# Group norm and a 3x3 sign convolution: all images in pairs, weights first, and a last group in three phases

### What does this kernel compute?

```python
def _gn(v, G=32, eps=1e-05):
    B_, C_, H_, W_ = v.shape
    g = v.reshape(B_, G, C_ // G, H_, W_)
    m = jnp.mean(g, axis=(2, 3, 4), keepdims=True)
    s = jnp.var(g, axis=(2, 3, 4), keepdims=True)
    return ((g - m) / jnp.sqrt(s + eps)).reshape(v.shape)

# x: [32, 64, 56, 56] f32, W: [64, 64, 3, 3] f32
bw = jnp.sign(W)          # forward value of clip(W) + stop_gradient(sign(W) - clip(W))
y = conv_general_dilated(_gn(x), bw, (1, 1), ((1, 1), (1, 1)), NCHW / OIHW)
out = x + y
```

### What does the change do?

All 32 images go in pairs, so there are 16 pairs, 32 groups, and no halves, pads or exchange of statistics between them. ScalarE asks for the weights ahead of everything else on its queue and makes their sign in one instruction; SyncE asks for all images. Pair 0 comes in three transfers of 32, 16 and 8 rows, the others in two of 32 and 24; four pairs are asked for at the start, and pair k + 4 in the turn of pair k. For the first chunk of pair 0 VectorE writes part of `hi`, and `xnorm` and `lo`. The warm-up has 16 rounds in place of 8. The last group is cut into phases of 14, 8 and 6 rows, the third in banks of the group before it.

```diff
-HEAD, TAIL = 3, 1
+AHEAD = 4
+WARM_UP = 16
...
+    NP = B // 2
+    LAST = 2 * NP - 1
+    phases = []
+    for e in range(2 * NP):
+        first = 28 * (e % 2)
+        here = 2 * (e % 2)
+        if e < LAST:
+            cuts = [(first, 7, here), (first + 14, 7, here + 1)]
+        else:
+            cuts = [(first, 7, here), (first + 14, 4, here + 1), (first + 22, 3, (here + 2) % 4)]
+        phases += [Phase(e // 2, e, row, n, bank, 4 + bank) for row, n, bank in cuts]
...
+    def pieces(k):
+
+        return [(0, 32), (32, 48), (48, 56)] if k == 0 else [(0, 32), (32, 56)]
...
+            for k in range(AHEAD):
+                for n in range(len(pieces(k))):
+                    start_load(sp, k, n)
...
+            for k in range(NP):
+                new = k + AHEAD
+                if XRING <= new < NP:
+
+                    sp.wait_ge(stored[new % XRING], 64 * (new // XRING))
+                if new < NP:
+                    start_load(sp, new, 0)
+                wait_added(2 * k)
+                store(k, 0, 14)
+                store(k, 14, 28)
+                if new < NP:
+                    start_load(sp, new, 1)
+                if 2 * k + 1 < LAST:
+                    wait_added(2 * k + 1)
+                    store(k, 28, 42)
+                    store(k, 42, 56)
+            for n, p in enumerate(phases[phases_before(LAST):]):
+                sp.wait_ge(home_done, LAST + 1 + n)
+                sp.wait_ge(away_done, 2 * (aways_before(LAST) + 1 + n))
+                store(NP - 1, p.first, p.first + 2 * p.rows)
...
-            pool.wait_ge(w_loaded, 16)
-            nc.gpsimd.tensor_scalar(w_pos[:], w_raw[:], 0.0, -1.0, ALU.is_gt, ALU.add).then_inc(w_step, 1)
-            nc.gpsimd.tensor_scalar(w_raw[:], w_raw[:], 0.0, 0.0, ALU.is_ge, ALU.add).then_inc(w_step, 1)
-            pool.wait_ge(w_step, 2)
-            nc.gpsimd.tensor_tensor(w_sign[:], w_raw[:], w_pos[:], ALU.add).then_inc(w_step, 1)
...
         def _(act):
-            start_load(act, 0, 1)
-            start_load(act, 0, 3)
             act.dma_start(w_raw[:], w.rearrange("o c h w -> o (c h w)")).then_inc(w_loaded, 16)
             act.wait_ge(eps_ready, 1)
             nc.scalar.activation(warm[:], eps[:], ACT.Sqrt, bias=eps[:])
+            act.wait_ge(w_loaded, 16)
+            nc.scalar.sign(w_sign[:], w_raw[:]).then_inc(w_signed, 1)
...
+                if (k, c) == (0, 0):
+                    b = SHARED
...
                 for c in range(len(chunks(k))):
-                    if c == 0:
-                        hi(k, c)
-                        if k >= EARLY:
-                            normalise(k, c)
-                    else:
+                    hi(k, c)
+                    if (k, c) != (0, 0):
                         normalise(k, c)
-                        hi(k, c)
-                if k + 1 < NU:
+                if k + 1 < NP:
                     deviation(k + 1)
-            move_away(NU - 2, units[NU - 2].parts - 1)
+            move_away(LAST - 2)
...
+            def pair_stats(k):
+                s = k % XRING
+                for n in range(NSTAT):
+                    a, b = n * STAT, (n + 1) * STAT
+                    if n == 0:
+                        dve.wait_ge(loaded[s][0], landed(k))
+                    if n == 4:
+                        dve.wait_ge(loaded[s][1], landed(k))
+                    if n == 6 and k == 0:
+                        dve.wait_ge(loaded_third, 16)
+                    nc.vector.bn_stats(stats[:, n, :], xbuf[:, s, a:b]).then_inc(blocks_ready, 1)
+
...
+            def early_chunk():
+
                 a, b = chunks(0)[0]
+                dve.wait_ge(coef_ready, 2)
+                nc.vector.tensor_scalar(at(halves[:, 0, 0, :], SHARED, b), at(xbuf[:, 0, :], SHARED, b),
+                                        coef[:, 0, 0:1], coef[:, 0, 1:2], ALU.mult, ALU.add).then_inc(hi_early, 1)
+                nc.vector.tensor_scalar(at(xnorm[:, 0, :], a, b), at(xbuf[:, 0, :], a, b),
+                                        coef[:, 0, 0:1], coef[:, 0, 1:2], ALU.mult, ALU.add).then_inc(xnorm_early, 1)
+                dve.wait_ge(hi_early, 1)
+                dve.wait_ge(hi_ready, 1)
                 dve.wait_ge(xnorm_early, 1)
-                dve.wait_ge(hi_ready, 1)
                 nc.vector.tensor_tensor(at(halves[:, 0, 1, :], a, b), at(xnorm[:, 0, :], a, b),
                                         at(halves[:, 0, 0, :], a, b), ALU.subtract).then_inc(lo_early, 1)
...
+            def add_phase(p, n):
+
+                size = p.rows * W
+                dve.wait_ge(conv_done, phases_before(LAST) + n + 1)
+                rows = at(xbuf[:, p.pair % XRING, :], p.first, p.first + p.rows)
+                nc.vector.scalar_tensor_tensor(rows, psum[:, p.home, 0:size], 1.0 / SCALE, rows,
                                                ALU.mult, ALU.add).then_inc(home_done, 1)
-                rows = blocks_of(k, 0, True)[:, j]
+                rows = at(xbuf[:, p.pair % XRING, :], p.first + p.rows, p.first + 2 * p.rows)
                 for here, there in ((LOW, HIGH), (HIGH, LOW)):
-                    nc.vector.scalar_tensor_tensor(rows[here], psum[there, 4 + bank, 0:BN], 1.0 / SCALE, rows[here],
+                    nc.vector.scalar_tensor_tensor(rows[here], psum[there, p.away, 0:size], 1.0 / SCALE, rows[here],
                                                    ALU.mult, ALU.add).then_inc(away_done, 1)
...
+            for k in range(2):
+                pair_stats(k)
+                coefficients(k)
+                if k == 0:
+                    early_chunk()
+            for k in range(NP):
 
                 if k >= 1:
-                    add_home(k - 1, units[k - 1].parts - 1)
-                if k + 2 < NU:
-                    unit_stats(k + 2, range(len(stat_blocks(k + 2))))
-                if not u.split:
-                    add_home(k, 0)
-                    add_away(k, 0)
-                if k + 2 < NU:
+                    add_home(2 * k - 1)
+                if 1 <= k < NP - 2:
+                    pair_stats(k + 2)
+                add_home(2 * k)
+                add_away(2 * k)
+                if k == 0:
+                    pair_stats(2)
+                if k < NP - 2:
                     coefficients(k + 2)
-            for j in range(2):
-                add_phase(NU - 1, j)
+            for n, p in enumerate(phases[phases_before(LAST):]):
+                add_phase(p, n)
...
+            for p in phases:
+                k, e = p.pair, p.group
+                end = p.first + 2 * p.rows
+                c = next(n for n, (a, b) in enumerate(chunks(k)) if min(end, H - 1) < b)
+
+                tiles = [(LOW, LOW, p.first, p.home), (HIGH, HIGH, p.first, p.home),
+                         (LOW, HIGH, p.first + p.rows, p.away), (HIGH, LOW, p.first + p.rows, p.away)]
                 for half in range(2):
                     if half == 0:
                         pe.wait_ge(hi_ready, chunks_before(k) + c + 1)
-                        if j == 0 and e >= 2:
-                            pe.wait_ge(home_done, homes_before(e - 1))
-                            if by_scalar(e - 2):
-                                pe.wait_ge(move_done, 2 * moves_before(e - 1))
+                        if (k, c) == (0, 0):
+                            pe.wait_ge(hi_early, 1)
+
+                        old = e - 1 if p.home // 2 != e % 2 else e - 2
+                        if old >= 0:
+                            pe.wait_ge(home_done, old + 1)
+                            if by_scalar(old):
+                                pe.wait_ge(move_done, 2 * moves_before(old + 1))
                             else:
-                                pe.wait_ge(away_done, away_before(e - 1))
-                    elif (k, c) == (0, 0):
-                        pe.wait_ge(lo_early, 1)
+                                pe.wait_ge(away_done, 2 * aways_before(old + 1))
                     else:
-                        pe.wait_ge(lo_ready, chunks_before(k) + c)
+                        wait_lower(k, c)
                     for n, t in enumerate(ORDER):
                         dy, dx = t // KW - 1, t % KW - 1
                         left, right = max(0, -dx), min(W, W - dx)
                         for lanes, cols, first, b in tiles:
-                            above, below = u.inside(lanes)
-                            r0, r1 = max(first, above - dy), min(first + BR, below - dy)
-                            outs = psum[cols, b, 0:BN].rearrange("p (h w) -> p h w", w=W)
+                            r0, r1 = max(first, -dy), min(first + p.rows, H - dy)
```

More of the change, by code:

```diff
@@ L20 @@
 NRING = 2
-WARM_UP = 8
-HEAD, TAIL = 3, 1
+AHEAD = 4
+WARM_UP = 16
 LOW, HIGH, ALL = slice(0, 64), slice(64, 128), slice(0, 128)
 @dataclass(frozen=True)
[L28 to L48, removed]
+class Phase:
+    pair: int
+    group: int
+    first: int
+    rows: int
+    home: int
+    away: int
```

(115 more changed lines are left out.)

106 lines of the change are left out of this document (25 added, 81 removed).

### Where does the old version spend its time?

The page is one execution under the profiler, slowest core; times in us unless marked ns, Lnnn a source line. Parts: engine busy times, 40 slices in busy tenths (PEclk is TensorE's granted clock), DMA queues, the critical chain, the costliest instruction groups (busy, mean ns, idle before and its releaser), DMA issues.

```text
span 222.1 us, 10135 instructions
## 1 busy us (share of the span) xinstructions
PE 196.0 (88%) x4658; PEld 177.4 (80%) x4658; DVE 159.7 (72%) x336; ACT 140.7 (63%) x130; POOL 139.5 (63%) x69
## 2 busy tenths in 40 slices
PE   0049887989998999999999999999999999999990
PEld 0036576877887999999899999989898989899980
DVE  2509999769988677777677888878787777493443
ACT  2015568998959568493939495867768593929020
POOL 2453357997794947676775939495767676776330
PEclk9999999999999999999999999999999999999997
DMA  6999995407997957869593949495943333332526
GB/s 156 230 330 420 415 371 152 123 31 217 303 407 281 344 203 269 313 218 366 181 378 155 353 181 352 180 353 219 283 162 148 148 149 148 148 148 99 196 108 184
DMA packets 14778, 52.29 MB, mean 235 GB/s; under 512 B 1872, under 2 KB 1872, under 8 KB 14736
## 3 DMA queue, kind: packets, MB, share of 16 engines
q1 hardware_dynamic: 14496, 51.09, 64.8%
q10 hardware_dynamic: 240, 0.56, 1.1%
HBM read 25.95 MB, written 25.69 MB: 233 GB/s over the span
## 4 chain that ended last, share of the span: by engine, by line
PE 74%; DVE 13%; POOL 3%; ACT 3%; DMA 3%; issue 2%; ACTq 1%; DVEq 0%
PE psum L527 73%; DVE stats L364 5%; DMA w_raw<-in_L_conv_W_dram 3%; DVE xbuf L424 1%; POOL w_pos L257 1%; POOL w_raw L258 1%; ACT halves L310 1%; ACT xnorm L304 1%; DVE xbuf L432 1%; DVE stats L375 1%; POOL halves L269 1%; DVE own L380 1%; ACT moved L321 1%; DVE xnorm L404 1%; POOL w_sign L260 1%
## 5 line engine op out<-in xcount | busy, mean ns | idle before, releaser
L527 PE MATMUL psum<-halves,w_taps 64*64 64x385 f16 (+2 forms) x4608 | 191.7, 325 | 6.3 <-POOL halves L269 2.0
L527 PEld LDWEIGHTS psum<-halves,w_taps 64*64 64x64 f16 x4608 | 174.7, 107 | 23.8 <-issue 4.5
L269 POOL TENSOR_TENSOR halves<-xnorm,halves 128x1624 f16<-128x1624 f32 (+5 forms) x37 | 101.0, 2747 | 31.3 <-ACT xnorm L304 20.8
L364 DVE BATCH_NORM_STATS2 stats<-xbuf 128x6 f32<-128x448 f32 (+1 forms) x114 | 60.9, 603 | 4.8 <-DMA xbuf<-in_x_dram 4.8
L310 ACT ACTIVATE halves<-xbuf,coef 128x1624 f16<-128x1624 f32 (+5 forms) x38 | 56.6, 1490 | 2.4 <-DVE coef L395 2.0
L278 POOL TENSOR_TENSOR xbuf<-xbuf,moved 128x784 f32<-128x784 f32 x17 | 31.6, 1857 | 36.3 <-ACT moved L321 36.3
L424 DVE SCALAR_TENSOR_TENSOR xbuf<-psum,xbuf 128x784 f32<-128x784 f32 x31 | 30.1, 972 | 32.4 <-PE psum L527 32.4
L304 ACT ACTIVATE xnorm<-xbuf,coef 128x1624 f32<-128x1624 f32 (+5 forms) x36 | 52.6, 1504 | 0.0
L321 ACT ACTIVATE moved<-psum 64x784 f32<-64x784 f32 x34 | 27.8, 819 | 24.9 <-PE psum L527 24.3
L432 DVE SCALAR_TENSOR_TENSOR xbuf<-psum,xbuf 64x784 f32<-64x784 f32 x28 | 27.2, 973 | 0.9
L299 ACT ACTIVATE std<-own,eps 128x1 f32<-128x1 f32 x18 | 5.3, 294 | 30.3 <-DVE own L380 30.3
(11 more groups left out here) (24 smaller groups left out, 23.5 us busy)
## 6 DMA issues: line engine op xcount, KB each, us to landing
out_dram<-xbuf SPq DMA_DIRECT2D x56, 392.0 KB, 3.5
xbuf<-in_x_dram SPq DMA_DIRECT2D x14, 896.0 KB, 7.3
xbuf<-in_x_dram SPq DMA_DIRECT2D x14, 672.0 KB, 8.8
out_dram<-xbuf SPq DMA_DIRECT2D x16, 196.0 KB, 2.9
xbuf<-in_x_dram SPq DMA_DIRECT2D x7, 210.0 KB, 6.3
xbuf<-in_x_dram SPq DMA_DIRECT2D x7, 196.0 KB, 6.3
xbuf<-in_x_dram ACTq DMA_DIRECT2D x1, 210.0 KB, 3.3
xbuf<-in_x_dram ACTq DMA_DIRECT2D x1, 196.0 KB, 4.4
```

The source lines that it names most:

```text
L269: nc.gpsimd.tensor_tensor(at(halves[:, k % HRING, 1, :], a, b), at(xnorm[:, k % NRING, :], a, b), at(halves[:, k % HRING, 0, :], a, b), AL ...
L364: nc.vector.bn_stats(stats[:, k % 2, n, :], xbuf[:, k % XRING, a:b]).then_inc(blocks_ready, 1)
L527: mm = pe.matmul(outs[:, r0 - first:r1 - first, left:right], w_taps[lanes, t, :], ins[:, :, left + dx:right + dx], start=(half == 0 and n ...
```

### How fast was the old version?

| what | value |
|---|---|
| median of 3 runs | 224.39 us (223.4 to 224.81) |
| the profiled execution, its own time | 223.87 us |
| its span | 222.1 us |
| TensorE matmul busy | 196.0 us (88%), x4658 |
| VectorE busy | 159.7 us (72%) |
| ScalarE busy | 140.7 us (63%) |
| GpSimd busy | 139.5 us (63%) |
| chain that ended last, TensorE's share | 74% |
| moved by DMA from 5 to 10 us | 230 GB/s |
| moved by DMA from 15 to 20 us | 416 GB/s |
| 128 x 784 ScalarE pass over an image | 1.03 us |
| 32 warm-up matmuls, busy | 3.5 us |

### What was expected?

TensorE was taken to set the time, with 32 groups at 187.2 us plus start, tail and losses between. The terms summed as 224.4 - 6 - 7.5 - 0.2 = 210.7 us; the forecast was 210.8 us, range 207.5 to 216.

### Faster or slower?

The edit saved 5.7% of the run time.

The changed kernel takes 211.2 us (median, 210.32 to 212.39) against 224.01 us before: ratio 0.943, 95% interval 0.9366 to 0.9493. The profiled execution took 211.82 us, with a span of 210.0 us.

A forecast was written before the change was run, and what follows sets the result against it.

The forecast's parts named there:

- Start: Stretch before the convolution: it starts at about 12.5 us instead of 18.65, or 13 to 14 if warm-up holds it; -6 us.
- the statistics of pair 0 decide: Start: 1.6 MB landing at about 7 us, blocks 3.78, small steps about 2.1, first rows 0.7; convolution at about 12.5.
- the caution about the warm-up: Start: the doubled warm-up, about 7 us at the old one's pace, might hold the convolution to 13 or 14 us.
- Middle: Losses between start and tail: 1 us expected in the early groups instead of 7.0, and 2 of 3.7 later; -7.5 us.
- VectorE pays coefficients for every single image: First five groups: 36.2 us for work of 29.25, 7.0 lost; pairs give VectorE about 10 us per 11.7 of TensorE.
- 7.0 to 1, 3.7 to 2: Middle: the 7.0 us lost in five groups becomes 1; of 3.7 us lost later, 2 stay.
- 2 of the 3.7 us lost later: Middle, after the first five groups: 2 us of the 3.7 us lost there were expected to remain.
- End: Tail of the kernel: last adds and store about -1.7 us, small matmuls +1.5 us; -0.2 us in the sum.
- Shrinking the last adds and store: End: last adds and store shrink from 14 rows an image to 6, about -1.7 us.
- The small matmuls: End: 144 matmuls with 4 and 3 rows may be bound by issue or weight load, at worst 41 ns each; +1.5 us.
- The other side: Early pairs wait on VectorE as pair 0 lands at 230 GB/s; small matmuls cost 2.9 us: about 227 us; slower 0.04.

### Why was the prediction right, and where its steps missed?

The main cause of the outcome is that TensorE, busy for the same 196.0 us, waits less in two places: it starts its first convolution 5.2 us earlier (13.45 for 18.65 us), and it no longer waits for the slow preparation of single images in the first five groups of 28 rows (0.5 us lost for 6.7). The prediction named both and gave 210.8 us; the kernel took 211.2.

**Start: -6 predicted, -5.2 measured.** It was argued that the sign of the weights on ScalarE lets the transposes go near 6 us, and that then the statistics of pair 0 decide at 12.5. With only the weights' path changed, the kernel before took 218.05 us instead of 224.55, so this half stands by itself; with the sign back on GpSimd the changed kernel took 215.04 us. The statistics came out as predicted: seven blocks from 6.06 to 9.85 us, coefficients at 11.94, the first scaled rows due near 12.8. The transposes came at 7.69, though: the weights, asked for first, landed only 6.1 us later beside the transfers of pair 0 (in the kernel before with the weights first, beside smaller transfers, 2.9 us). With the later transposes the sixteen rounds of warm-up lasted until the convolution began at 13.45, some 0.6 us after those rows were ready, so the caution about the warm-up came true. With eight rounds the convolution started at 12.42, in part because the image's data came 0.4 us earlier in that trace, and the time was the same, 211.23 us.

**Middle: -7.5 predicted, -6.5 measured.** "VectorE pays coefficients for every single image" was right about the engine, though its terms (7.0 to 1, 3.7 to 2) add up to -7.7. Two more images treated singly made the kernel before 5.9 us slower (230.45 against 224.55), 8.55 us for each where TensorE needs 5.9. What the prediction didn't see is why: not the chain of small steps, but two copies of statistics across the halves, 0.18 us each by themselves, which took up to 1.91 us in that kernel while GpSimd subtracted. Without them the kernel before took 220.6 us instead of 224.37 and lost 3.1 us in the first five groups instead of 6.7. Pairs need no such copies. Of the other 3.1 us about half are waits where single images meet the first pairs; the changed trace no longer has them, but their cause is read from one trace and not tested by itself. Nor was it tested apart what the new order of loads and VectorE's share in the first rows, which came together with the pairs, gave or took.

The size was off in one more term. "2 of the 3.7 us lost later" rested on 5.85 us for a group, one interval between two adds. Such intervals alternate, 5.85 and 5.97; a pair of groups takes 11.82. With 5.91 the later loss before is 2.1, not 3.7, and it stayed: 1.8. Half of it (1.1 us before, 1.0 after) is waits of TensorE that the profile ascribes to no engine; the cause of the rest is open.

**End: -0.2 predicted, -0.4 measured, both its terms wrong.** Shrinking the last adds and store was to give 1.7 us. It gave nothing in the time: with the last group back in two phases the kernel took 210.81 us against 211.2. The adds did shrink: the last one ended 1.25 us after TensorE with three phases and 1.8 with two, though they queued on VectorE for 0.1 to 0.2 us. The store did not: 168 KB took 3.4 us to land, the last 392 KB with two phases 2.5, and the stretch behind the last add was 3.9 us against 3.0. In other traces it was 3.4 to 3.8 us, so its scatter hides what the adds gain; the cause of it is open. The small matmuls were to cost 1.5 us. They cost nothing: 8 and 6 rows took 2.95 us, as one phase of 14.

**The other side** was 227 us, if the first pair's data landed at 230 GB/s and VectorE held every early pair. The first statistics began at 6.06 us instead of 4.90, ran to 9.85 without a gap, and TensorE waited for no load. The 230 GB/s were measured from 5 to 10 us with single images on the way; with pairs the same stretch had 366.

So 210.8 is near the measured time partly by luck. The prediction took off 13.7 us in all; the spans of the two traces differ by 12.1 and the medians by 12.8. Start and middle were together 1.8 us too hopeful against the traces. The sum started from 224.4 instead of the 224.0 of all runs, the medians are 0.7 us further apart than the traces, and the two wrong terms of the end cancelled each other.

### What carries over to other kernels?

Take a span apart at the bottleneck engine: its first useful instruction, its steady pace (over a whole period, not one interval), what is lost in between, and the tail; then ask of each part which wait ends last. Look at the longest duration of each small instruction, not only the mean: a copy that takes ten times its own time names the neighbour that blocks it. Before the end of a kernel is cut finer, look at what lies behind the last add as well: a gain of half a microsecond in the adds is of no use while the last store, though smaller, takes as long or longer. And count such ends from the bottleneck engine's own end, or a start that happened to come earlier passes for a gain at the end.

### What did the runs show of the hardware?

- A VectorE copy of 64 x 48 float32 took 0.18 us alone and 1.91 us beside a GpSimd subtraction, and ended with it; beside GpSimd's first step on the weights it took 0.57 and 0.18 us. Block statistics of 448 columns took 0.61 to 0.63 us each, and seven in a row 3.78, whatever GpSimd did.
- With only the weights' path changed, after 3.1 us without work, the first convolution matmuls took 530 ns each instead of 327 for about 5 us (61 in a window of 5 us, 130 in the next), the granted clock reading 1.00 throughout. With eight warm-up rounds in the changed kernel, after 0.71 us without work, they were fast at once. But in the kernel without the copies, after 0.21 us without work, they took 530 ns as well for about 1.4 us, and of the same 64 warm-up matmuls some took 577 ns and some 349, in shares that differ from trace to trace. So the idle time alone does not tell which pace the first matmuls have. The Trainium skill, page "TensorE: Matmul & The Clock Gate", section "What's actually happening", has an idle array run at 1.2 instead of 2.4 GHz; 530 for 327 ns after 3.1 us without work goes that way, short of a factor of two, and the clock column of this profile doesn't show it.
- Transfers of one image in halves moved 230 GB/s from 5 to 10 us with the DMA share at 1.05, pairs in the stretch after them 416 GB/s with 1.01. In the changed kernel the rate from 5 to 10 us was 366 GB/s.
- TensorE stops once to three times in the span for 0.3 to 1.4 us with nothing that the profile shows; the places move from kernel to kernel, and one kernel had none. The cause is open.
